# Twenty-five expert tiles of the first five groups ahead of the last group's stores, the other fifty-four by a second table

## The diff under test

The tiles are counted in two parts. `EARLY = 25` tiles are made of full blocks of 128 rows among what the first five groups stored; `LATE = 54` take all the other rows. VectorE copies the counts when five groups are placed (`early_count`, iteration 7) and works out a table of the 25 tiles in iteration 9 (`early_table`), between `step_o(7)` and `residual(7, 0)`. SyncE reads the 25 rows into registers, waits for the stores of the first five groups alone, and loads the first eight tiles. `xe` has memory of its own now. Behind the routing of the last group TensorE reads 5 words of experts and starts. The table of the late tiles is worked out with one tile to a partition, in four small steps of VectorE between the first tiles; at step 8 TensorE turns its two columns into rows. Late tiles wait for all the stores and the pad rows as before. GpSimd's queue keeps its order: the last group's eight stores and the pad, and then the stores to `y_d`. TensorE's first two transposes use the banks in the other order, and the second waits until `place(7)` has read its bank. Tiles beyond the last full one read 128 rows without a place in `y_d` (`DEAD_ROW`), which SyncE fills by one DMA. The core of the diff, less indented:

```
--- before.py
+++ after.py
@@ -34,8 +34,16 @@
 ROW = D + 2
 PITCH = TOKENS + P
 EXPERT_TILES = (TOKENS * TOPK + E * (P - 1)) // P
+EARLY_GROUPS = 5
+EARLY = -(-(EARLY_GROUPS * GT * TOPK - E * (P - 1)) // P)
+LATE = EXPERT_TILES - EARLY
+DEAD_ROW = E * PITCH
 PACK = 6
-WORDS = -(-EXPERT_TILES // PACK)
+EARLY_WORDS = -(-EARLY // PACK)
+LATE_WORDS = -(-LATE // PACK)
+ROWS_AT_ONCE = 9
+TABLE_STEP = 8
+LATE_WORDS_STEP = EARLY - 2
 LAG = 3
 DEEP = 8
 TF = 2
...
+    xe = [xe_all[:, i, :] for i in range(DEEP)]
     xeT = [qT[0][:, i, 0:D].rearrange("p (c t) -> p c t", c=KC) for i in range(2)]
     sg = [kT[:, 0, i * F:(i + 1) * F] for i in range(2)]
...
@@ -388,26 +387,36 @@
         if n:
             sp.wait_ge(dw_in, 16 * n)
         sp.dma_start(dw[:, n * E_PIECE:(n + 1) * E_PIECE, :], w_down[n * E_PIECE:(n + 1) * E_PIECE].rearrange("e f d -> f e d")).then_inc(dw_in, 16)
...
+    def load_rows(k, row):
+        since(sp, hh_ok, k, DEEP)
+        sp.dma_start(xe[k % DEEP], routed[bass.ds(row, P), :]).then_inc(xe_in[k % DEEP], 16)
+    early_regs = [sp.alloc_register(f"early_row{m}") for m in range(EARLY)]
+    sp.wait_ge(early_row_ok, 1)
+    sp.load(early_regs, early_row[0:1, :])
+    early_rows = [sp.snap(r, donate=True, min_val=0, max_val=DEAD_ROW) for r in early_regs]
+    for i in range(2):
+        sp.wait_ge(scattered[i], 16 * TG * TOPK * ((EARLY_GROUPS + 1 - i) // 2))
+    for k in range(DEEP):
+        load_rows(k, early_rows[k])
+    sp.wait_ge(pad_slot_ok, 1)
+    sp.dma_start(routed[DEAD_ROW:DEAD_ROW + P, :].rearrange("(p k) r -> p (k r)", k=PADS), pad[0:P // PADS, :, :].rearrange("p k r -> p (k r)")).then_inc(dead_put, 16)
+    for k in range(DEEP, EARLY):
+        load_rows(k, early_rows[k])
+    late_sets = [[sp.alloc_register(f"late_row{i}_{m}") for m in range(ROWS_AT_ONCE)] for i in range(LATE // ROWS_AT_ONCE)]
+    sp.wait_ge(late_row_ok, 1)
+    for i in range(LATE // ROWS_AT_ONCE):
+        sp.load(late_sets[i], late_row[0:1, i * ROWS_AT_ONCE:(i + 1) * ROWS_AT_ONCE])
+        late_rows = [sp.snap(r, donate=True, min_val=0, max_val=DEAD_ROW) for r in late_sets[i]]
+        if i == 0:
             for i_ in range(2):
                 sp.wait_ge(scattered[i_], 16 * TOPK * TILES // 2)
             sp.wait_ge(padded, 16)
...
+            sp.wait_ge(dead_put, 16)
+        for m in range(ROWS_AT_ONCE):
+            load_rows(EARLY + i * ROWS_AT_ONCE + m, late_rows[m])
     for j in range(DEEP):
         sp.wait_ge(y_put[j], 16 * ((EXPERT_TILES - j + DEEP - 1) // DEEP))
...
     g_.iota(pad_no[:, :], [[1, PADS]], base=Y_ROWS, channel_multiplier=0, allow_small_or_imprecise_dtypes=True)
     g_.iota(pad_at[:, 0:1], [[0, 1]], base=0, channel_multiplier=PADS, allow_small_or_imprecise_dtypes=True)
-    g_.iota(tile_no[:, :], [[1, EXPERT_TILES]], base=0, channel_multiplier=0, allow_small_or_imprecise_dtypes=True)
+    g_.iota(tile_no[:, :], [[1, EARLY]], base=0, channel_multiplier=0, allow_small_or_imprecise_dtypes=True)
+    g_.iota(tile_of[:, :], [[0, 1]], base=0, channel_multiplier=1, allow_small_or_imprecise_dtypes=True)
+    g_.memset(taken[:, :], 0.0)
+    g_.memset(early_of[:, :], 0.0)
+    g_.memset(packing[:, :], 0.0)
     g_.memset(cum[0][:, :], 0.0)
...
+    for i in range(PACK):
+        g_.affine_select(out=packing[:, :], in_=packing[:, :], compare_op=ALU.not_equal, fill=float(E ** i), base=-i, pattern=[[-PACK, LATE_WORDS]], channel_multiplier=1)
+        pool.drain()
...
@@ -550,7 +567,6 @@
         if isinstance(k, int) and k < 3:
             return
         since(pool, ye_copied, k, 3)
-        stand(pool)
         n = (j - 3) % DEEP
         g_.indirect_dma_start(y_d, bass.IndirectOffsetOnAxis(ap=di[:, n:n + 1], axis=0), ye[n], None,
                               bounds_check=Y_ROWS - 1, oob_is_err=False).then_inc(y_put[n], 16)
...
+            a_.activation(xeT[j % 2], bank[1 - j % 2][:, 0:D].rearrange("p (c t) -> p c t", c=KC), ACT.Copy).then_inc(xeT_copied, 1)
         if not (isinstance(k, int) and not 1 <= k <= EXPERT_TILES):
...
@@ -994,6 +1010,56 @@
         v.tensor_reduce(causal[:, :], seen[:, :, :].rearrange("p b j -> p j b"), AX.X, ALU.add)
         dve.drain()
         v.tensor_scalar(causal_b[:, :], causal[:, :], 1.0, -NEG, ALU.subtract, ALU.mult).then_inc(causal_ok, 1)
+    def early_count():
+        dve.drain()
+        v.scalar_tensor_tensor(out=full[:, :], in0=expert_no[:, :], scalar=-float(PITCH), in1=filled[:, :], op0=ALU.mult, op1=ALU.add)
+    def running(first):
+        for n, step_ in enumerate((1, 2, 4, 8)):
+            dve.drain()
+            v.tensor_tensor(cum[(n + 1) % 2][:, E // 2:], cum[n % 2][:, E // 2:], cum[n % 2][:, E // 2 - step_:E // 2 + E - step_], ALU.add)
+            if n == 0:
+                first()
+        dve.drain()
+        return cum[0][:, E // 2:]
+    def early_table():
+        dve.drain()
+        v.tensor_scalar(full[:, :], full[:, :], 1.0 / P, 0.5 - 0.25 / P, ALU.mult, ALU.subtract)
+        v.tensor_tensor(sel[:, :], eighth[:, :], expert_no[:, :], ALU.mult)
+        dve.drain()
+        v.tensor_scalar(full[:, :], full[:, :], MAGIC, None, ALU.add)
+        v.tensor_reduce(pad_at[:, 2:3], sel[:, :], AX.X, ALU.add)
+        dve.drain()
+        v.tensor_scalar(full[:, :], full[:, :], MAGIC, None, ALU.subtract)
+        v.scalar_tensor_tensor(out=pad_at[:, 0:1], in0=pad_at[:, 2:3], scalar=-float(P), in1=pad_at[:, 0:1], op0=ALU.mult, op1=ALU.add)
+        dve.drain()
+        v.tensor_copy(cum[0][:, E // 2:], full[:, :])
+        ends = running(lambda: v.tensor_scalar(jump[:, :], full[:, :], -float(P), float(PITCH), ALU.mult, ALU.add))
+        v.tensor_tensor(past[:, :, :], tile_no[:, :].unsqueeze(2).to_broadcast([P, EARLY, E]), ends.unsqueeze(1).to_broadcast([P, EARLY, E]), ALU.is_ge)
+        v.tensor_scalar(taken[:, 1:E + 1], ends, float(EARLY), None, ALU.min)
+        dve.drain()
+        v.tensor_tensor(skip[:, :, :], past[:, :, :], jump[:, :].unsqueeze(1).to_broadcast([P, EARLY, E]), ALU.mult)
+        v.tensor_tensor(early_of[:, 0:E], taken[:, 1:E + 1], taken[:, 0:E], ALU.subtract)
+        dve.drain()
+        v.tensor_reduce(ek, skip[:, :, :], AX.X, ALU.add)
+        v.tensor_tensor(jump[:, :], early_of[:, 1:E + 1], early_of[:, 0:E], ALU.subtract)
+        dve.drain()
+        v.scalar_tensor_tensor(out=early_row[:, :], in0=tile_no[:, :], scalar=float(P), in1=ek, op0=ALU.mult, op1=ALU.add).then_inc(early_row_ok, 1)
+        v.tensor_scalar(jump[:, :], jump[:, :], float(P), float(PITCH), ALU.mult, ALU.add)
+        v.tensor_tensor(base_row[:, :], tile_of[:, :], early_of[:, 0:1], ALU.add)
+        dve.drain()
+        v.tensor_reduce(ek, past[:, :, :], AX.X, ALU.add)
+        v.tensor_scalar(base_row[:, :], base_row[:, :], float(P), None, ALU.mult)
+        dve.drain()
+        v.tensor_tensor(ek_all[:, :, :], ek_all[:, :, :], place_of[:, :].unsqueeze(1).to_broadcast([P, EARLY_WORDS, PACK]), ALU.mult)
+        dve.drain()
+        with nc.allow_low_precision(reason="sums of whole numbers below 2**24"):
+            v.tensor_reduce(early_expert[:, :], ek_all[:, :, :], AX.X, ALU.add).then_inc(early_expert_ok, 1)
     def iteration(it):
         residual(it - 3, 1)
...
+        if it == EARLY_GROUPS + 2:
+            early_count()
+        if it == GROUPS + 1:
+            early_table()
...
     dve.drain()
+    v.scalar_tensor_tensor(out=cnt[:, :], in0=expert_no[:, :], scalar=-float(PITCH), in1=filled[:, :], op0=ALU.mult, op1=ALU.add)
     v.tensor_tensor(sel[:, :], eighth[:, :], filled[:, :], ALU.mult)
...
     dve.drain()
+    v.tensor_scalar(cnt[:, :], cnt[:, :], float(P - 1), 1.0 / P, ALU.add, ALU.mult)
     v.tensor_reduce(pad_at[:, 1:2], sel[:, :], AX.X, ALU.add)
...
     dve.drain()
...
+    v.tensor_scalar(cnt[:, :], cnt[:, :], 0.5 - 0.25 / P, MAGIC, ALU.subtract, ALU.add)
+    v.tensor_tensor(pad_at[:, 1:2], pad_at[:, 1:2], pad_at[:, 0:1], ALU.add)
     dve.drain()
...
+    v.scalar_tensor_tensor(out=cum[0][:, E // 2:], in0=cnt[:, :], scalar=MAGIC, in1=early_of[:, 0:E], op0=ALU.subtract, op1=ALU.subtract)
     dve.wait_ge(pad_ok, 1)
...
+    v.tensor_scalar(pad[:, :, D], pad_no[:, :], 0.0, None, ALU.add).then_inc(pad_slot_ok, 1)
+    v.tensor_copy(pad_i[:, :], pad_at[:, 1:2]).then_inc(padi_ok, 1)
+    late_ends = running(lambda: v.scalar_tensor_tensor(out=late_jump[:, :], in0=cum[0][:, E // 2:], scalar=-float(P), in1=jump[:, :], op0=ALU.mult, op1=ALU.add))
+    def late_table(s):
+        if s == 1:
+            v.tensor_scalar(late_past[:, :], late_ends, tile_of[:, 0:1], None, ALU.is_le)
+        if s == 2:
+            dve.drain()
+            v.tensor_tensor(late_skip[:, :], late_past[:, :], late_jump[:, :], ALU.mult)
+            v.tensor_reduce(which[:, :], late_past[:, 0:E - 1], AX.X, ALU.add)
+        if s == 3:
+            dve.drain()
+            v.tensor_reduce(row_of[:, :], late_skip[:, :], AX.X, ALU.add)
+        if s == 4:
+            dve.drain()
```

(38 more changed lines are left out.)

113 lines of the change are left out of this document (28 added, 85 removed).

## What the kernel has to compute

```
x = x + attn(cond(x, subjects, w1), wq, wk, wv, wp)     # 128 x 32 tokens of width 256
h = cond2(x, conditions, w2)                            # a 32 x 32 mixing matrix per batch item
probs = softmax(h @ router_w)                           # 16 experts
weights, idx = top_k(probs, 2); weights /= sum(weights)
for each token and each of its two experts e:
    g, u = h @ gate_w[e], h @ up_w[e]                   # 256 -> 96
    y += weight * ((silu(g) * u) @ down_w[e])           # 96 -> 256
x = x + y
```

## Baseline

| | us |
|---|---|
| median of 3 runs | 414.71 (414.15 to 419.21) |
| the profiled execution | 413.27 |
| its span, first to last instruction | 411.5 |
| busy: TensorE, VectorE, ScalarE, GpSimd | 311.3, 256.4, 250.7, 210.8 |

### Profiler output for the unedited kernel

How to read it: one execution, slowest core, us unless ns; L and a number is a source line. 1 busy time by engine, 2 the same in 40 slices (tenths; PEclk the granted TensorE clock), 3 DMA queues, 4 the chain that set the end, 5 groups by cost and what they waited for, 6 DMA issues and landing times.

```text
span 411.5 us, 10289 instructions
## 1 busy us (share of the span) xinstructions
PE 311.3 (76%) x3281; PEld 233.4 (57%) x3281; DVE 256.4 (62%) x880; ACT 250.7 (61%) x589; POOL 210.8 (51%) x258
## 2 busy tenths in 40 slices
PE   5575998989898999989693601999999999991000
PEld 1342465757575666747372400989988999880000
DVE  2544477899989889998784382344444444440865
ACT  9253578788897988788765710566666666660000
POOL 7145234233483856667536672267766776673000
PEclk9799899999999999999986855899999999996555
DMA  6624555553557363646665777466676666623999
GB/s 204 185 91 108 119 109 120 109 118 67 136 159 170 108 178 81 159 89 177 160 167 153 212 240 264 133 172 174 179 191 178 181 170 192 160 59 110 371 400 347
DMA packets 76900, 68.89 MB, mean 167 GB/s; under 512 B 41002, under 2 KB 65967, under 8 KB 76720
## 3 DMA queue, kind: packets, MB, share of 16 engines
q1 hardware_dynamic: 65008, 43.76, 43.3%
q0 software_dynamic: 7296, 20.02, 13.3%
q10 hardware_dynamic: 4544, 4.46, 3.2%
HBM read 35.36 MB, written 30.62 MB: 160 GB/s over the span
## 4 chain that ended last, share of the span: by engine, by line
PE 28%; issue 21%; POOL 14%; DVE 10%; DMA 9%; ACT 9%; SPq 4%; DVEq 2%; POOLq 1%; ACTq 1%
POOL y_d L555 11%; SPq L416 4%; PE bank L1267 4%; DMA arena<-y_d 4%; PE bank L1150 3%; PE bank L1303 3%; PE bank L1252 3%; PE bank L1239 3%; PE bank L1188 2%; PE bank L1173 2%; ACT cen L592 2%; PE bank L1278 2%; POOL routed L516 2%; DMA qT<-in_L_cond_weights,ids 2%; ACT cen L601 1%
## 5 line engine op out<-in xcount | busy, mean ns | idle before, releaser
L555 POOL DMA_INDIRECT y_d<-cen,di x79 | 77.7, 983 | 46.3 <-issue 33.4
L516 POOL DMA_INDIRECT routed<-hrow,posi x64 | 63.9, 998 | 17.2 <-issue 16.8
L1095 DVE SCALAR_TENSOR_TENSOR kT<-kT,hrow,bank 128x96 f32<-128x96 f32 x79 | 24.8, 314 | 70.1 <-ACT kT L775 70.1
L1409 PE MATMUL bank<-arena,qT 128*128 x316 | 66.0, 332 | 0.0
L497 POOL TENSOR_TENSOR sc<-sc,mx 128x512 f32<-128x512 f32 x28 | 29.5, 1052 | 45.0 <-DVE mx L900 44.7
L1409 PEld LDWEIGHTS bank<-arena,qT 128*128 128x128 f32 x316 | 50.7, 194 | 0.5 <-issue 0.4
L1419 PE MATMUL bank<-arena,sc 96*128 x158 | 47.3, 381 | 0.0
L1403 PE MATMUL bank<-ident,hrow 128*128 128x128 f32 x158 | 31.3, 281 | 18.5 <-DMA hrow<-routed 18.5
L780 ACT ACTIVATE cen<-bank 128x256 f32<-128x256 f32 x79 | 30.3, 384 | 23.5 <-PE bank L1419 23.3
L770 ACT ACTIVATE qT<-bank 128x256 f32<-128x256 f32 x79 | 29.8, 378 | 19.4 <-PE bank L1403 19.4
L1403 PEld LDWEIGHTS bank<-ident,hrow 128*128 128x128 f32 x158 | 22.6, 145 | 26.8 <-DMA hrow<-routed 18.9
(11 more groups left out here) (178 smaller groups left out, 698.2 us busy)
## 6 DMA issues: line engine op xcount, KB each, us to landing
hrow<-routed SPq DMA_DIRECT2D x79, 129.0 KB, 2.4
arena<-y_d SPq DMA_DIRECT2D x16, 512.0 KB, 12.4
v_d<-v_sb SPq DMA_DIRECT2D x8, 544.0 KB, 3.9
vx<-v_d SPq DMA_DIRECT2D x32, 136.0 KB
X<-in_x SPq DMA_DIRECT2D x8, 512.0 KB, 3.6
out_x<-X ACTq DMA_DIRECT2D x16, 256.0 KB, 8.5
arena<-kT SPq DMA_DIRECT2D x60, 64.0 KB
arena<-in_L_ffn_gate_w SPq DMA_DIRECT2D x4, 384.0 KB, 4.4
```

The source lines that it names most:

```text
L516: g_.indirect_dma_start(routed, bass.IndirectOffsetOnAxis(ap=posi[g % 2][:, t, k:k + 1], axis=0), hrow[:, g % 2, t, k, :], None).then_inc( ...
L555: g_.indirect_dma_start(y_d, bass.IndirectOffsetOnAxis(ap=di[:, n:n + 1], axis=0), ye[n], None, bounds_check=Y_ROWS - 1, oob_is_err=False) ...
L1095: v.scalar_tensor_tensor(out=hh[n % 2], in0=sg[n % 2], scalar=xe[n][:, D + 1:D + 2], in1=bank[2 + n % 2][:, F:2 * F], op0=ALU.mult, op1=AL ...
L1409: last = t_.matmul(bank[2 + n][:, 0:2 * F], xeT[n][:, c, :], gu[:, c, bass.ds(expert(k - 1), 1), :].rearrange("p o f -> p (o f)"), start=( ...
```

## Measured

New time over old: 0.9719, so faster.

The changed kernel takes 404.23 us in the median of 10 runs, the kernel before 415.71 in 10: a ratio of 0.9719 (95% interval 0.9681 to 0.9756), 2.8% faster. The forecast was 405.8 us, and the time lies in its range. The ratios compare fast runs with fast runs and the medians take in all runs, so the two need not divide into each other exactly. The way there was another one in part: TensorE started earlier than I had it, and then stood still at tile 8 for the first store to `y_d`, which I had given 3 us of slack.

What follows compares the result with a forecast made beforehand. TensorE bounds the expert stage, so only an earlier start wins: 9.8 - 0.35 (step 8) - 1.0 (step 23) = 8.5 us; 414.7 - 8.5 = 406.2, set to 405.8 for possibly earlier weights; range 401.5 to 410.5.

Steps and rivals of the forecast that it cites:

- S: Moment of TensorE's first expert transposes: forecast to move from 255.72 to 245.9 us (bounds 244.1 to 248.9), 9.8 us won.
- The weights (a): Condition for the expert start: second down piece landed at 244.1 us (243 to 245), up to 1 us earlier.
- (c): First tile's rows: SyncE reads 25 words in 5.0 us, load lands in 2.7, at 245.9 us (243.1 to 248.7).
- The register loads (b, c): Before the expert start: TensorE's 5 words take 1.0 us behind the weights, SyncE's 25 words 5.0 ahead of row loads.
- The early table (d): VectorE's table takes 6.1 us, ready before SyncE and TensorE ask; delays the last group's chain by 2.3 us.
- Does GpSimd follow?: At the stage's start: GpSimd free at 253.2 us, first result stored at 253.7, keeps up; tile 8 has 3 us slack.
- the first rival: GpSimd is the bound: TensorE waits at tile 8 for store 0; about 401.5 us, chance 0.09.
- the second rival: First tiles' rows come late or in gaps, the pad meeting loads of tiles 7 to 12; about 410 us, chance 0.19.
- signs of being wrong: First tile's load before 242 or after 249 us, TensorE waiting for `y_put` at tile 8, or a cadence other than 1.416.
- the late words: TensorE's queue reads 9 words at step 23, costing 1.0 us (0.6 to 2.2).
- The third rival: Early tiles cut up by waits keep TensorE's clock low, 1.92 us a tile; with 35 such tiles 422 us, chance 0.04.
- The fourth: Some SyncE or TensorE wait is met only with the last group's stores; 413.5 to 415.5 us, chance 0.06.

Runs made afterwards that it cites:

- r3_wait_all: The changed kernel, but SyncE waits for all 64 stores of `routed` and the pad before loading the first eight tiles: 417.90 us, ratio 1.005 of before.
- r1_split: The changed kernel with the second half of the early table moved behind `residual(7, 1)`: 403.01 us, ratio 0.9669 of before.
- r1_pad_late: The changed kernel with the pad issued behind the first eight stores to `y_d`: 405.54 us, ratio 0.9709 of before.
- r2_pad_twice: The changed kernel with the pad's transfer issued twice, the second into a spare buffer: 411.18 us, ratio 0.9884 of before.
- r2_pad4: The changed kernel with split early table, 16 `di` columns, and the pad in four parts behind stores 5, 7, 9, 11: 399.93 us, ratio 0.9586 of before.
- r1_fill: The changed kernel with 22 useless small TensorE products in step 10, ahead of the wait for tile 8: 403.44 us, ratio 0.9709 of before.
- r3_down_later: The changed kernel with TensorE waiting for the down weights only at step 3: 403.13 us, ratio 0.9695 of before.
- r2_late_split_di16: The changed kernel with pad behind the eighth store to `y_d`, split early table and 16 `di` columns: 401.34 us, ratio 0.9655 of before.
- r1_after: The changed kernel run again with no edit, base for the others: 404.38 us, ratio 0.9713 of before.

## Looking back

### Why the prediction came out right, and where it did not hold

**What bounds it and what moves it** was right: S is what the change moves, and without the early start the rest is 0.5% slower (r3_wait_all).

**The weights (a)** came earlier than I allowed. The second down piece is issued 9.6 us behind `s_p` in the first profile of the changed kernel, 11.4 in the second and 9.6 to 11.5 in all in which it has its old place, against 13.6 before: 2 to 4 us earlier, where I had allowed up to 1. Nearly all of that arises in the landings of the pieces ahead of the early table. It landed 1.7 and 1.2 us ahead of S in the two profiles, and the rows held S, as (c) has it.

**The register loads (b, c)** were over-sized. I took 0.20 us a word from TensorE's 14: the 25 words took 2.41 us (2.08 to 2.65 in the other profiles) and not 5.0, TensorE's 5 took 0.78 (up to 0.96) and not 1.0, its 9 took 0.86, of which 0.5 us reached the pace, and not 1.0. A price for each word is the wrong form: SyncE's late loads of 9 words took 2.40 us in the median, as long as the 25. The Trainium skill's 200 ns for a register (Runtime: NRT & Kernel Launch, Instruction fetch mechanics) is not borne out by either: it is 0.10 us each for the 25 words and 0.27 for those 9. In before's frame the first rows were issued at 236.6 us where I had 243.1, about 4 us of it by the down piece's earlier issue and 2.6 by the load. They landed after 5.1 us and not 2.7; they stand behind the down piece in SyncE's queue. S came to 241.9 in before's frame, where I had 245.9: 13.8 us won and not 9.8. In the second profile it is 12.9.

**The early table (d)** took 6.6 us (6.1 forecast) and pushed `residual(7, 0)` by 2.8 (2.3). The chain behind it lost 3.7 us until `posi`; the extra 0.9 goes with TensorE's low clock (the mixing products took 1.2 us longer), which I named and left out of the sum. With half of the table moved away store 0 comes 2.9 us earlier, and the median is 1.4 us lower (r1_split).

**"Does GpSimd follow?" is the step that failed.** In before's frame I had store 0 issued at 253.7, landed at 257 to 258 and needed at 261.2. It was issued at 254.0, landed at 259.7 and was needed at 257.2 (S + 15.3). Two errors make the gap, and by these figures neither would have made it alone. S came 4 us earlier: with the landing of 3.2 us that I had, store 0 would have landed at 257.2, just in time. And the landing took 5.75 us and not 3.2: with my S it would still have been in time, by 1.5 us. So the slack of 3 us that I gave the store rested on a late start. The landing is long because of the pad, issued at 249.60 and landed 8.6 us later, behind which the store stands. I had the pad's 7.5 us and had asked only what it does to tile loads, at 0.3 us; the store's landing I took from the full stage, in which no pad moves. The runs show the pad's hold wherever it stands: a store 9.01 us (r1_pad_late), a tile load 9.32 (r1_split), a gap of 7.3 when it is doubled (r2_pad_twice), and none when it is cut in four (r2_pad4). So the first rival (GpSimd's first store is the bound) describes this kernel, at 404 us and not at its 401.5 (its own terms, 414.7 - 13.9 + 1.0, give 401.8), and the pad that the second rival names is what holds the store. Two of the signs of being wrong that the prediction lists came true: the first tile's load was issued at 238.6 us, earlier than 242, and TensorE waited for `y_put` at tile 8.

For the tile loads, which are not on the pad's queue, the Trainium skill (DMA: Bandwidth & Descriptors, Queues, rings and completion order) says that a DMA engine changes between queues only at the end of a packet. The trace agrees: from 252 to 257 us 99 packets of SyncE's queue moved beside 122 of the pad's, each of which kept an engine for 0.63 us. Store 0 is on the pad's own queue, and its first packet moves behind the pad's last one (259.8 and 257.8 us).

**The number** was right by luck in part: terms that I had wrong offset each other. In the second profile, whose 404.35 us lie at the median, S came 12.9 us earlier where I had 9.8; the gap took 1.6 of that and the late words 0.5, and the last store to `y_d` came 10.8 us earlier, counted from `s_p`, where I had 8.5. In the first profile it came 7.8 earlier: 13.8 won at S, less 2.4 in the gap, 2.7 at the low clock and 0.5 for the words leave 8.2, so 0.4 us stay unexplained. The base was off as well, 414.7 in three runs and 415.7 in ten. From that base 11.5 us were won and not the 8.9 of the forecast.

**The third rival**, the clock, was real in kind in some profiles (two tiles in the first) and shows no effect in the medians (r1_fill). My price for it was too low: a tile at the low level took 2.77 us in the gap's wake and not 1.92, which I had from step 2, where the product by down does not run yet. **The fourth** did not occur.

In the expert stages of all profiles the granted clock fell to the low level (0.50) behind or in waits of TensorE of 2.2 us (r3_down_later), 2.4, 4.2 (r1_pad_late) and 7.3 us (r2_pad_twice), and stayed at the high one (1.00) behind those of 1.4 (r2_late_split_di16), 1.5 (r1_split) and 1.6 us (r1_after). What lies between was not tried. Open is also how the ten weight pieces come to be issued 2 to 4 us earlier than before, with a single profile of before to compare with.

### What to carry to other kernels

When work is pulled forward next to a stage that moves a lot, price each small transfer's landing at that place and not from the quiet stage: here what was issued beside one large indirect store landed at about its end or later. Cutting the store into four parts took the wait away; moving it only moved the wait. A slack that is worked out from a late start shrinks by each microsecond that the start comes earlier. And when a wait goes, list what becomes due at the same moment: here weights, rows and the last routing came within two microseconds of each other, and taking away the wait for the weights alone gained nothing that the runs show (r3_down_later).

### What the runs showed of the hardware

- One indirect store of 128 x 16.5 KB takes 8.6 to 10.0 us to land beside the expert stage, and 7.5 (before) and 7.2 us (r3_wait_all) where no tile is loaded beside it. A store of 128 x 1 KB or a load of 129 KB issued just behind it lands 9.0 to 9.5 us after its own issue (r1_pad_late, r1_split, r2_late_split_di16), in the kernel before in 2.0 to 4.5. With the pad in four parts no load takes more than 4.1 us (r2_pad4).
- While the pad's packets of 16.4 KB move, SyncE's queue moves 20 packets of about 1 KB per us, and 212 per us behind it (after).
- The time of a register load does not follow its words: on TensorE 5 words take 0.78 to 0.96 us, 9 words 0.86 to 1.13 and 14 words 2.80; on SyncE 25 words take 2.08 to 2.65 us, 9 words 0.79 to 2.45 with medians of 2.0 to 2.4, and 8 words 0.53 to 2.00 (before).
- Back to back, GpSimd issues an indirect DMA of 128 rows every 1.26 to 1.30 us in most cases, while the pad moves and behind it; single ones take up to 1.7.
